# Softmax sums written by matmuls and one division for two sequences, in a fused attention and experts kernel

## The edit

The values' tile has zeros in place of the ones, and a new tile `ones` holds zeros, ones, zeros (16 columns each). In each step `weigh` issues 16 matmuls in place of 8. Eight write the context: the two heads of a column group are accumulated into the same columns, each with its values in its own half of the 32 rows. Eight write the sums in the same way, with `ones`, so that each value's partition holds its head's sum, 242 columns further on. The bank holds the contexts of two sequences, then their sums. After every second step ScalarE takes `ln` and `exp(-x)` of both sums straight from the bank, and VectorE multiplies the two contexts by that into the destination. Copy, shuffles, biases and GpSimd's two instructions are gone. The first `weigh` of a pair waits for the division of the pair before.

```diff
@@ weigh (TensorE)
                 pe.wait_ge(exp_done.sem, exp_done.at(q, step + 1))
-                pe.wait_ge(ctx_out.sem, ctx_out.at(q, step))
+                if b % 2 == 0:
+                    pe.wait_ge(norm_done.sem, norm_done.at(q, step // 2))
                 pe.nop(nofuse=True)
-                for h in range(H):
-                    j, g = divmod(h, 2)
-                    at = (b * H + h) * HP - g * DH
-                    m = pe.matmul(psum[HP * j:HP * (j + 1), 7, g * T:(g + 1) * T],
-                                  v_one[par][0:T, at:at + HP],
-                                  probs[b % 2][0:T, h * T:(h + 1) * T], start=True, stop=True, skip_group_check=True)
+                for part in range(2):
+                    for g in range(2):
+                        for j in range(H // 2):
+                            h = 2 * j + g
+                            at = (b * H + h) * HP - g * DH
+                            of = v_one[par][0:T, at:at + HP] if part == 0 else ones[0:T, (1 - g) * DH:(1 - g) * DH + HP]
+                            col_at = (2 * part + b % 2) * T
+                            m = pe.matmul(psum[HP * j:HP * (j + 1), 7, col_at:col_at + T], of,
+                                          probs[b % 2][0:T, h * T:(h + 1) * T], start=g == 0, stop=g == 1,
+                                          skip_group_check=True)
                 m.then_inc(av_done.sem, 1)
@@ reciprocals (ScalarE)
-                act.wait_ge(sums_done.sem, sums_done.at(q, step + 1))
-                act.wait_ge(rec_done.sem, rec_done.at(q, step))
-                act.activation(log_sums[:, :], sums[:, :], ACT.Ln).then_inc(log_done.sem, 1)
-                act.wait_ge(log_done.sem, log_done.at(q, step + 1))
-                act.wait_ge(norm_done.sem, norm_done.at(q, step - 1))
-                for g in range(2):
-                    half = slice(g * T, (g + 1) * T)
-                    ins = act.activation(recip[b % 2][:, half], log_sums[:, half], ACT.Exp, bias=col[f"keep_{g}"], scale=-1.0)
-                ins.then_inc(rec_done.sem, 1)
+                if b % 2 == 0:
+                    return
+                pair = step // 2
+                act.wait_ge(av_done.sem, av_done.at(q, step + 1))
+                act.wait_ge(rec_done.sem, rec_done.at(q, pair))
+                act.activation(log_sums[:, :], psum[:, 7, 2 * T:4 * T], ACT.Ln).then_inc(log_done.sem, 1)
+                act.wait_ge(log_done.sem, log_done.at(q, pair + 1))
+                act.wait_ge(norm_done.sem, norm_done.at(q, pair))
+                act.activation(recip[:, :], log_sums[:, :], ACT.Exp, scale=-1.0).then_inc(rec_done.sem, 1)
@@ setup (VectorE)
             for t_ in v_one:
-                dve.memset(t_[:, :], 1.0)
+                dve.memset(t_[:, :], 0.0)
+            for i in range(3):
+                dve.memset(ones[:, i * DH:(i + 1) * DH], float(i == 1))
@@ VectorE, called after the row maximum of the step after
-            def spread_sums(q, unit, b, step):
-
-                dve.wait_ge(av_done.sem, av_done.at(q, step + 1))
-                dve.wait_ge(norm_done.sem, norm_done.at(q, step - 1))
-                dve.tensor_copy(ctx_raw[b % 2][:, :], psum[:, 7, 0:2 * T]).then_inc(ctx_out.sem, 1)
-                dve.wait_ge(ctx_out.sem, ctx_out.at(q, step + 1))
-                dve.wait_ge(log_done.sem, log_done.at(q, step))
-                dve.nop(nofuse=True)
-                for g in range(2):
-                    half = slice(g * T, (g + 1) * T)
-                    ins = dve.stream_shuffle(sums[:, half], ctx_raw[b % 2][:, half], [DH * (1 - g)] * HP)
-                ins.then_inc(sums_done.sem, 1)
+            def norm_ctx(q, unit, b, step):
+
+                if b % 2 == 0:
+                    return
+                dst = mla_ctx if unit == 0 else expert_ctx[(unit - 1) % 2]
+                dve.wait_ge(rec_done.sem, rec_done.at(q, step // 2 + 1))
+                if unit >= 3:
+                    dve.wait_ge(wo_done.sem, wo_done.at(q, unit - 1))
+                dve.tensor_tensor(dst[:, (b - 1) * T:(b + 1) * T], psum[:, 7, 0:2 * T], recip[:, :],
+                                  ALU.mult).then_inc(norm_done.sem, 1)
@@ GpSimd
-            def norm_ctx(q, unit, b, step):
-
-                dst = mla_ctx if unit == 0 else expert_ctx[(unit - 1) % 2]
-                raw = ctx_raw[b % 2]
-                pool.wait_ge(rec_done.sem, rec_done.at(q, step + 1))
-                pool.tensor_tensor(raw[:, :], raw[:, :], recip[b % 2][:, :], ALU.mult).then_inc(scaled.sem, 1)
-                pool.wait_ge(scaled.sem, scaled.at(q, step + 1))
-
-                if unit >= 3:
-                    pool.wait_ge(wo_done.sem, wo_done.at(q, unit - 1))
-                pool.tensor_tensor(seq(dst, b), raw[:, 0:T], raw[:, T:2 * T], ALU.add).then_inc(norm_done.sem, 1)
```

More of the change, by code:

```diff
@@ L72 @@
 GATE_SCALE = float(D ** -0.5)
-COLS = ("conv_b", "gamma", "beta", "gate_b", "q_g", "q_b", "kv_g", "kv_b", "zero", "keep_0", "keep_1")
+COLS = ("conv_b", "gamma", "beta", "gate_b", "q_g", "q_b", "kv_g", "kv_b", "zero")
 ECOLS = ("bq", "bk", "bf1_0", "bf1_1", "bf1_2", "bf1_3", "bf2", "g1", "be1", "bv")
@@ L109, in at @@
                 return q * self.n + (self.n + k)
-        sums, log_sums = sb("sums", 2 * T), sb("log_sums", 2 * T)
-        recip, ctx_raw = ([sb(f"{n}{i}", 2 * T) for i in range(2)] for n in ("recip", "ctx_raw"))
-        const = {name: recip[0] if name == "causal" else sb(name, n) for name, n in CONSTS}
+        log_sums, recip = sb("log_sums", 2 * T), sb("recip", 2 * T)
+        const = {name: recip if name == "causal" else sb(name, n) for name, n in CONSTS}
         c_ = const
@@ L148, in build_program @@
         probs = [sb("probs0", H * T), sb("probs1", H * T)]
+        ones = sb("ones", 3 * DH)
         neg_max = [sb("neg_max0", H, BF16), sb("neg_max1", H, BF16)]
@@ L214, in build_program @@
                       for n in ("q_in", "k_in"))
-        a_done, max_done, b_done, exp_done, av_done, ctx_out, sums_done, log_done, rec_done, scaled, norm_done = signals(
-            "a_done max_done b_done exp_done av_done ctx_out sums_done log_done rec_done scaled norm_done", STEPS)
+        a_done, max_done, b_done, exp_done, av_done = signals("a_done max_done b_done exp_done av_done", STEPS)
+        log_done, rec_done, norm_done = signals("log_done rec_done norm_done", STEPS // 2)
         (xbo_done, res_done, stats_done, aggr_done, veps_done, rstd_done, zs_done, zsT_done, x1T_done) = signals(
@@ L476, in weigh @@
                 pe.wait_ge(exp_done.sem, exp_done.at(q, step + 1))
-                pe.wait_ge(ctx_out.sem, ctx_out.at(q, step))
+                if b % 2 == 0:
+                    pe.wait_ge(norm_done.sem, norm_done.at(q, step // 2))
                 pe.nop(nofuse=True)
-                for h in range(H):
-                    j, g = divmod(h, 2)
-                    at = (b * H + h) * HP - g * DH
-                    m = pe.matmul(psum[HP * j:HP * (j + 1), 7, g * T:(g + 1) * T],
-                                  v_one[par][0:T, at:at + HP],
-                                  probs[b % 2][0:T, h * T:(h + 1) * T], start=True, stop=True, skip_group_check=True)
+                for part in range(2):
[8 more added lines that the diff above has]
+                                          skip_group_check=True)
                 m.then_inc(av_done.sem, 1)
             def out_proj(q, unit, src, w, e, i):
-                pe.wait_ge(norm_done.sem, norm_done.at(q, (unit + 1) * G))
+                pe.wait_ge(norm_done.sem, norm_done.at(q, (unit + 1) * G // 2))
                 for b in range(G):
@@ L1192, in first @@
                     if b:
-                        spread_sums(0, 0, b - 1, b - 1)
-                spread_sums(0, 0, G - 1, G - 1)
+                        norm_ctx(0, 0, b - 1, b - 1)
+                norm_ctx(0, 0, G - 1, G - 1)
                 a_norm2(0, 6)
@@ L1311, in turn @@
                     if i:
-                        spread_sums(*steps[i - 1])
+                        norm_ctx(*steps[i - 1])
                     more(unit - 1 if unit else E, b)
-                spread_sums(*steps[-1])
+                norm_ctx(*steps[-1])
                 if not ahead:
@@ L1417, in first @@
                 r_lows(0)
-                for b in range(G):
-                    norm_ctx(0, 0, b, b)
                 ahead_power(0, 3)
@@ L1456, in more @@
                         ahead_power(n, {0: 0, 2: 1, 3: 2}[e])
-                for i, (_, unit, b, _) in enumerate(steps):
-                    if i:
-                        norm_ctx(*steps[i - 1])
+                for _, unit, b, _ in steps:
                     more(unit - 1 if unit else E, b)
-                norm_ctx(*steps[-1])
                 if not ahead:
@@ L1502, in layouts @@
     ukv = n["L0_attn_W_ukv"]
-    value_lane = np.arange(D) // DH % 2
-    keep = [np.where(value_lane == g, 0, MASKED).astype(f)[:, None] for g in range(2)]
     bf1 = n["L0_ffn_bf1"].reshape(E, FC, D)
```

(2 more changed lines are left out.)

## The computation

```python
attn = softmax(q @ k.T * scale)              # per head, 121 x 121 (causal in the first)
ctx = attn @ v                               # 8 heads x 16 values = 128
x = x + ctx @ Wo.T                           # then norm, W1, gelu, W2, gelu, norm
```

## The kernel as it stood

| what | value |
|---|---|
| profiled execution, its time / span | 975.62 / 973.6 |
| TensorE matmuls busy | 820.7 (84%), 7688 instructions |
| VectorE, ScalarE, GpSimd busy | 649.0 (67%), 598.1 (61%), 448.1 (46%) |
| chain that ended last | PE 40%, POOL 20%, DVE 17%, issue 13%, ACT 5% |
| copy of the context, L1093, VectorE | 144 x 0.402 |
| shuffles of the sums, L1099, VectorE | 288 x 0.294 (71.6 busy in all) |
| logarithm, L823, ScalarE | 144 x 0.408 |
| exponentials, L828, ScalarE | 288 x 0.389 (98.4 busy in all) |
| context matmuls, L482, TensorE | 2304 x 0.276 (93.9 busy in all) |
| mean granted TensorE clock, by core | 0.942 to 0.949 of full speed |

### Its profile

One profiled execution on the slowest core, in us unless ns is written; L12 is line 12 of the kernel. 1 busy time (PEld: TensorE's weight loads), 2 busy tenths in 40 slices (PEclk: granted clock), 3 DMA queues, 4 the chain that ended last, 5 costly groups with the idle time before them and its releaser, 6 DMA issues.

```text
span 973.6 us, 22183 instructions; the slowest of 8 cores (965.7 to 973.6 us)
## 1 busy us (share of the span) xinstructions
PE 820.7 (84%) x7688; PEld 555.5 (57%) x7688; DVE 649.0 (67%) x2270; ACT 598.1 (61%) x1102; POOL 448.1 (46%) x643
## 2 busy tenths in 40 slices
PE   5975656888989998889889998889889998886896
PEld 2432434676665556676765466766755576775343
DVE  2443234887874678997765688878746789876266
ACT  2432136688756567787665667888565677875442
POOL 0002023777752245787541347777521457775011
PEclk9995677999999999999899999999899999999798
DMA  4793104424220033243300223342200333340000
GB/s 119 180 290 111 48 1 123 111 77 125 69 65 1 15 98 84 78 109 90 106 1 1 67 68 101 87 124 70 65 1 17 87 94 88 100 124 2 1 0 11
DMA packets 70790, 73.16 MB, mean 75 GB/s; under 512 B 8199, under 2 KB 67607, under 8 KB 70423
## 3 DMA queue, kind: packets, MB, share of 16 engines
q1 hardware_dynamic: 70391, 71.61, 27.4%
q10 hardware_dynamic: 288, 0.14, 0.1%
HBM read 16.45 MB, written 0.99 MB: 18 GB/s over the span
## 4 chain that ended last, share of the span: by engine, by line
PE 40%; POOL 20%; DVE 17%; issue 13%; ACT 5%; DMA 2%; SPq 1%; DVEq 0%; POOLq 0%; ACTq 0%
PE psum L778 10%; PE psum L727 10%; POOL ctx_raw L1404 5%; PE psum L404 5%; DVE neg_max L1085 3%; POOL h1T L1409 3%; POOL xbo L1453 3%; PE psum L510 3%; PE psum L491 3%; DVE sums L1099 2%; POOL rstd L1385 2%; DVE st L1060 2%; PE psum L557 2%; DVE ctx_raw L1093 2%; PE psum L505 1%
## 5 line engine op out<-in xcount | busy, mean ns | idle before, releaser
L1085 DVE TENSOR_REDUCE neg_max<-psum 121x8 bf16<-121x968 f32 x144 | 166.8, 1159 | 40.3 <-PE psum L439 27.1
L1404 POOL TENSOR_TENSOR ctx_raw<-ctx_raw,recip 128x242 f32<-128x242 f32 x144 | 102.3, 711 | 174.9 <-ACT recip L828 174.9
L816 ACT ACTIVATE probs<-psum 121x968 f32<-121x968 f32 x144 | 139.4, 968 | 42.0 <-PE psum L466 41.9
L999 ACT ACTIVATE h1T<-psum,ecols 128x484 f32<-128x484 f32 x128 | 84.1, 664 | 90.3 <-PE psum L727 86.1
L1385 POOL TENSOR_TENSOR rstd<-veps,minus_half 121x4 f32<-121x4 f32 x64 | 64.6, 1010 | 151.5 <-DVE veps L1069 151.5
L778 PE MATMUL psum<-h1T,w 128*128 128x484 f32 x256 | 125.6, 578 | 2.9 <-ACT h1T L999 2.9
L439 PE MATMUL psum<-k_stack,q_stack 96*121 96x121 bf16 (+1 forms) x1152 | 95.0, 228 | 38.7 <-DVE neg_max L1085 24.7
L727 PE MATMUL psum<-x1T,w 128*128 128x484 f32 x256 | 126.3, 583 | 0.0
L823 ACT ACTIVATE log_sums<-sums 128x242 f32<-128x242 f32 x144 | 58.7, 408 | 109.2 <-DVE sums L1099 108.5
L439 PEld LDWEIGHTS psum<-k_stack,q_stack 96*121 96x121 bf16 (+1 forms) x1152 | 83.5, 141 | 71.8 <-DVE neg_max L1085 32.6
L828 ACT ACTIVATE recip<-log_sums,cols 128x121 f32<-128x121 f32 x288 | 98.4, 389 | 4.7
(11 more groups left out here) (142 smaller groups left out, 1430.4 us busy)
## 6 DMA issues: line engine op xcount, KB each, us to landing
q_stack<-q_part SPq DMA_DIRECT2D x216, 121.0 KB, 2.4
k_stack<-k_part SPq DMA_DIRECT2D x216, 121.0 KB, 2.4
x1T<-in_x SPq DMA_DIRECT2D x16, 468.8 KB, 5.7
w<-in_w SPq DMA_DIRECT2D x2, 2048.0 KB, 15.3
out<-acc SPq DMA_DIRECT2D x3, 242.0 KB
wo<-in_wo SPq DMA_DIRECT2D x1, 512.0 KB, 6.4
bo_rows<-in_bo_rows SPq DMA_DIRECT2D x1, 512.0 KB, 9.7
wq<-in_wq SPq DMA_DIRECT2D x1, 512.0 KB, 7.3
```

The costliest lines, as they stand in the source:

```text
L816: act.activation(probs[b % 2][0:T, :].rearrange("p (a c) -> p a c", a=2), psum[0:T, 2:4, 0:C], ACT.Exp, scale=MLA_SCALE if unit == 0 else ...
L1085: dve.tensor_reduce(neg_max[b % 2][0:T, :].rearrange("p (a h) -> p a h", a=2), psum[0:T, 0:2, 0:C].rearrange("p a (h k) -> p a h k", h=HG) ...
L1404: pool.tensor_tensor(raw[:, :], raw[:, :], recip[b % 2][:, :], ALU.mult).then_inc(scaled.sem, 1)
```

## Forecast, written ahead of the run

The prediction took TensorE to become the limit in place of GpSimd: 58 us of sums against 97 us idle, gaining about 10 to 12 us if 30 stay idle, plus a few from a shorter tail; 964 us expected, between 942 and 990.

## On the chip

Change in run time: -1.3%.

The kernel takes 958.2 and 959.6 us, against 971.12 us before: a ratio of 0.987, with a 95% interval of 0.9838 to 0.9902.

A forecast was written before the change was run, and what follows sets the result against it.

The forecast's parts named there:

- The price of the sums in a step: TensorE's context matmuls: sixteen more passes for the sums add 0.40 us a step at the recorded pace, 0.57 at worst.
- 97 us of TensorE's idle time: TensorE after the setup: 58 us of sums set against it; no gain if 50 us idle remain, 10 to 12 if 30.
- The way to the other side: Attention steps: passes cost 0.57 us each step, or even steps wait for the pair's division; ends near 985 us; slower 0.33.
- GpSimd sets the pace of the attention stage: Attention before: waits run through GpSimd from 402.48 to 431 us; its two instructions cost 1.1 of about 3.9 us a step.
- TensorE becomes the limit, so the stage gains at most 3%: Attention, 380 to 460 us: TensorE's busy time goes from 69.4 to 77.6 of 80 us; small waits eat part of the gain.
- The shorter way from the context to the output projection: First attention and stage ends: tail falls from 3.1 us to about 1.5, worth a few us.

## Afterwards

### Why the prediction was right, and where its reasons were not

The forecast was 964 us, with a range of 942 to 990, and faster more likely than not; the kernel takes 958 to 960 us, 1.3% less than before. That the number came so near is in part luck: two effects of several microseconds that pull opposite ways, TensorE's clock and a slower standardizing of the tokens, were not in the sum.

**The main cause of the gain** is the time taken from VectorE and GpSimd, together. With the same number of passes on TensorE, the kernel with the old work on the other engines had a median span of 981.9 us and the changed one 953.1: that relief is worth 28.8 us. Either engine's part put back alone took the whole gain: VectorE's copy and shuffles, with the waits for the copy, raised the changed kernel to 979.2 us, GpSimd's two instructions, on scratch tiles that nothing waited for, to 975.0. Each is most of the 28.8 by itself, so the two do not add up; both had to go. ScalarE's part put back cost 2.7 us. Against the relief stands the price of the sums: the old kernel with eight more matmuls a step went up by 11 to 14 us, to 981.9, and the changed kernel with most of its sums left out went from 953.1 to 941.8, 11 us.

**The price of the sums in a step** was put at 0.40 us and is 0.40: the group of passes holds TensorE for 0.97 us, before 0.57. The 58 us that this makes were then set against 97 us of TensorE's idle time, with 30 to 50 left over. That was right: 35.9 us of idle time are left after the setup (732 us less 696.11 busy), and only 11 to 14 of the 58 us lengthen the kernel; the rest falls where TensorE stood anyway. The way to the other side, 0.57 us a step or even steps that wait for the division of the pair before, did not come: TensorE shows no wait of the context matmuls for that division.

**"GpSimd sets the pace of the attention stage"** was half right. In two units of 14.9 us before, doubled context matmuls cost nothing, so something other than TensorE set the pace there; but GpSimd was busy for 12.3 us of such a unit and VectorE for 13.5, so GpSimd was not the fuller of the two. Putting GpSimd's work back into the changed kernel took 22 us while GpSimd was busy for just 404.65 of 755 us, and a third of it, one multiplication for two sequences, took 25. It runs beside VectorE there when VectorE standardizes the tokens that TensorE waits for: four such instructions took 2.46 us in that run, 2.09 in the changed kernel, and 1.10 to 1.12 in every kernel whenever GpSimd was idle. And TensorE's clock fell behind waits: with GpSimd's two instructions back it ran at 1.2 GHz for 35.8 us in place of 6.8. Stretches of that run with and without such time show that a microsecond of it cost about half a microsecond, so some 14 of the 22 us are the clock, by this estimate. Why the four slow down no run here isolates. The Trainium skill, page "SBUF — State Buffer", section "SBUF: two separate sides", says that GpSimd and certain VectorE instructions share a port pair that one of them holds alone for a whole instruction; the lengthening agrees in kind, and no run here shows a port.

**"TensorE becomes the limit, so the stage gains at most 3%"** was too simple. Ordinary units after take 15.73 us, of which TensorE is busy 14.56, and with 1.6 us of sums taken out of them still 14.89. What paces the stage is a chain through TensorE and VectorE: the waits for the tokens grew from 9.7 to 17.3 us, and those for the row maximum are 12.9. In the last group, with no work ahead, units were 14.0 to 14.5 us and one 16.3 before and are 15.73 now, and that group gained nothing.

**The shorter way from the context to the output projection** was counted at a few microseconds. The wait of that projection fell from 30.8 us to 1.5, but with one GpSimd multiplication back in that way the wait was 2.2 us, and the time was 977.9. So the wait's size was not its worth. Each of the first three feed-forward stages took 56.0 us before, on cores with full clock, and 54.8 after; with that multiplication back it took 54.8 too, so GpSimd's place in the way is not what these 1.2 us hang on, and which part of the change they come from is open.

**The term that was missing** is TensorE's clock. Before, TensorE ran at 1.2 GHz for a median of 30.7 us after the setup, and after for 6.8. If it had work all that time, half of the difference, 12 us, is the most that this gives; part of the time it stood, so it is less. The sum of the prediction took one clock throughout. Drops that the timelines show come behind waits of TensorE: on one core of the changed kernel a wait of 2.55 us for a transfer was followed by 6.8 us at 1.2 GHz and made a stretch 5.1 us longer, and with GpSimd's one multiplication back, TensorE stood for 1.24 and 0.44 us, and then ran its passes in 1.77 us in place of 0.97. With the sums left out TensorE has less work and more waits, and ran at 1.2 GHz for 37.5 us; with GpSimd's work back for 35.8. So in the changed kernel the sums also keep TensorE at work, and by the same bound up to (37.5 - 6.8) / 2 = 15 us of their time comes back through the clock. How much of the 14 to 17.6 us between the median spans is the clock and how much the waits themselves stays open; no run held the clock and kept the waits.

### What to carry to other kernels

Work that a waiting engine takes over can cost less than its length (11 to 14 of 58 us here), and work that is taken from an engine with spare time can be worth more than its place in the chain shows (22 us for GpSimd, which was half idle; some 14 of them through TensorE's clock): add the work alone to the old kernel, and put it back alone into the new one, and the two effects can be read apart. The costliest wait of the profile before (30.8 us) was not what the change was worth: it stayed away when the time came back. Look also at what an engine that is relieved does next: here GpSimd came to other work beside VectorE's standardizing, and that grew from 1.4 to 2.09 us. And a wait of TensorE has a second price when the clock falls behind it, so the granted clock belongs in the sum.

### What the runs showed of the hardware

Four VectorE instructions from SBUF to SBUF (`TENSOR_SCALAR`, 121x128, fp32) took 1.10 to 1.12 us whenever GpSimd was idle, and 1.56 to 3.32 us with GpSimd at work for over 90% of their length; that held in every trace of these eight kernels. The 16 extra passes of 121 columns into four column groups cost 25 ns each. Leaving 51 us of matmuls out of the kernel raised the time that TensorE ran at 1.2 GHz from 6.8 to 37.5 us, and just 11 us came off the span. And where the same stretch of a kernel stood with and without time at 1.2 GHz, each microsecond of it cost about half a microsecond (203.4 to 203.8 us with none, 205.0 to 205.3 with 3.4 us).
